# Slots and banks of a decoder layer: query part 5, three units, the router and the first batch's values

## The diff under test

- `spare_bank` replaces `in_spare_bank`. EX 7 is written to `oT_ps`; L2, and V 5 of every batch but the first, to `wo_ps`. They leave the ring of two banks. Two waits guard this.
- At slot 20, where group 4 begins, ACT and DVE handle Q 5 between the second and the third head of the softmax, not behind the fourth.
- Slots: LG 9 to 11, EX 0 12 to 13, GT 21 to 19, BI and V 5 change places (22 and 23), the gate weights and table 10 to 12, the copy of the context 9 to 10.
- First batch: one values unit at each of slots 3, 7, 11, 15, 16, 17 (V 0 to V 5); before, V 0 and V 1 at 3, V 2 at 7, V 3 at 11, V 4 at 18 and V 5 at 23.
- The key sum stays on VectorE, as before.

```diff
     8: [("Q", 3, 0), ("K", 3, 0)],
-    9: [("LG", 0, -1)],
-    11: [("V", 3, 0)],
-    12: [("K", 4, 0), ("EX", 0, -1)],
+    11: [("V", 3, 0), ("LG", 0, -1)],
+    12: [("K", 4, 0)],
+    13: [("EX", 0, -1)],
...
-    19: [("Q", 4, 0), ("EX", 6, -1)],
+    19: [("Q", 4, 0), ("EX", 6, -1), ("GT", 0, -1)],
     20: [("Q", 5, 0), ("K", 5, 0)],
-    21: [("EX", 7, -1), ("GT", 0, -1)],
-    22: [("BI", 0, -1)],
-    23: [("V", 5, 0)],
+    21: [("EX", 7, -1)],
+    22: [("V", 5, 0)],
+    23: [("BI", 0, -1)],
...
-FIRST_PLAN = {3: [("V", 0, 0), ("V", 1, 0)], 16: [], 18: [("L2", 0, 0), ("V", 4, 0)]}
+FIRST_PLAN = {3: [("V", 0, 0)], 7: [("V", 1, 0)], 11: [("V", 2, 0)], 15: [("V", 3, 0)], 16: [("V", 4, 0)],
+              17: [("V", 5, 0)], 18: [("L2", 0, 0)], 22: []}
...
-    "context": 9,
-    "gate weights": 10,
-    "gate table": 10,
+    "context": 10,
+    "gate weights": 12,
+    "gate table": 12,
...
-            return b == 0 and kind in ("Q", "K") and g == 1
+            if b == 0 and kind in ("Q", "K") and g == 1:
+                return oT_ps if kind == "Q" else wo_ps
+            if (kind, g) == ("EX", E - 1):
+                return oT_ps
+            if kind == "L2" or (kind, g) == ("V", NG + 1) and b > 0:
+                return wo_ps
+            return None
...
 (values, on PE)
+                if g == NG and b > 0:
+                    pe.wait_ge(expert_added.sem, expert_added.at(b, -1, 2 * E))
 (project, on PE, g == NG)
+                    pe.wait_ge(v_ready.sem, v_ready.at(b, off, NG + 2))
...
 (ACT, body)
+                    now = list(enumerate(units(b, s)))
                     if valued and exists(b, valued[0]):
                         oT_out(b, *valued)
+                    elif begins and g == NG:
+                        n, (kind, h, off) = now.pop(0)
+                        unit(b, bank_of(b, s, n)[:], kind, h, off)
                     if begins:
                         exponentials(b, g, 2)
...
 (DVE, body)
                     if valued and exists(b, valued[0]):
                         oT_low(b, *valued)
+                    elif begins and g == NG:
+                        n, (kind, h, off) = now.pop(0)
+                        unit(b, bank_of(b, s, n)[:], kind, h, off)
                     if begins:
                         reciprocal(b, g, 2)
...
-                        if [s, n] == AT["norm 2"]:
+                        if [s, n] == AT["norm 2"] and b > 0:
                             second_norm(b)
```

More of the change, by code:

```diff
@@ L344, in exists, with spare_bank @@
             return 0 <= b + off < B
-        def in_spare_bank(b, kind, g):
-            return b == 0 and kind in ("Q", "K") and g == 1
+        def spare_bank(b, kind, g):
+            if b == 0 and kind in ("Q", "K") and g == 1:
[5 more added lines that the diff above has]
+            return None
         OPENING = next(s for s in PLAN for kind, _, _ in PLAN[s] if kind == "L1") + 1
@@ L378, in layer @@
         RING = [(b, s, n) for b in range(B) for s in range(SLOTS) for n, (kind, g, off) in enumerate(units(b, s))
-                if not in_spare_bank(b + off, kind, g)]
+                if not spare_bank(b + off, kind, g)]
         RING.insert(0, (-1, OPENING - 1, 0))
@@ L394, in bank_of @@
             kind, g, off = units(b, s)[n]
-            if in_spare_bank(b + off, kind, g):
-                return oT_ps if kind == "Q" else wo_ps
-            return unit_ps[RING.index((b, s, n)) % 2]
+            return spare_bank(b + off, kind, g) or unit_ps[RING.index((b, s, n)) % 2]
         OWN = (slice(0, HD), slice(HD, P))
@@ L663, in unit @@
                 ps = bank_of(b, s, n)
-                if not in_spare_bank(b + off, kind, g):
+                if not spare_bank(b + off, kind, g):
                     pe.wait_ge(*bank_before(b, s, n))
@@ L952, in body @@
                         nc.scalar.activation(flat(ct_hi[:]), flat(xn[:]), ACT.Copy).then_inc(ctx_hi_ready.sem, 1)
-                    for n, (kind, h, off) in enumerate(units(b, s)):
+                    for n, (kind, h, off) in now:
                         unit(b, bank_of(b, s, n)[:], kind, h, off)
```

## The program it belongs to

```python
# self attention: rotary q and k, no mask
x = x + attn(layernorm(x), Wq, Wk, Wv) @ Wo
# cross attention: k and v from ctx, a mask by query row
dots = einsum('bhnd,bhmd->bhnm', q, k) * SCALE - (1 - mask)[:, None, :, None] * 1e6
x = x + softmax(dots) @ v @ Wout + bout
# experts: softmax(x @ Wg), the top 2, gates scaled to sum to 1
h = layernorm(x)
out = sum(gates * (h @ We + be)[top_2])
x = x + out
```

## The kernel as it stood

| | |
|---|---|
| time, median of 3 runs | 496.44 us (495.3 to 496.82) |
| profiled execution, its own time | 496.17 us |
| its span, slowest core (1) | 494.4 us; the others 486.4 to 493.8 |
| mean granted clock, core 1 / fastest core (2) | 0.965 / 0.989 |
| PE busy | 452.7 us (92%) |
| DVE / ACT / POOL busy | 337.6 (68%) / 277.7 (56%) / 181.6 us (37%) |
| chain that ended last | PE 59%, DVE 18%, ACT 12%, issue 4%, DMA 2% |

### Profiler output for the unedited kernel

How to read it: one execution, slowest core, us unless ns; L and a number is a source line. 1 busy time by engine, 2 the same in 40 slices (tenths; PEclk the granted TensorE clock), 3 DMA queues, 4 the chain that set the end, 5 groups by cost and what they waited for, 6 DMA issues and landing times.

```text
span 494.4 us, 9769 instructions; the slowest of 8 cores (486.4 to 494.4 us)
## 1 busy us (share of the span) xinstructions
PE 452.7 (92%) x3550; PEld 387.8 (78%) x3550; DVE 337.6 (68%) x1003; ACT 277.7 (56%) x812; POOL 181.6 (37%) x179
## 2 busy tenths in 40 slices
PE   7779966999999999899999999799999999799877
PEld 6658856798888777688888887698888877689675
DVE  4787945678998756366788847457788856655356
ACT  4456753988756623477666541477656651467610
POOL 2743521554764411233554420333444530333300
PEclk9879987999999999899999999799999999899999
DMA  8972220000000000000000000010000000000000
GB/s 219 290 171 85 63 80 23 3 23 23 0 3 1 12 0 7 23 23 23 1 3 1 12 0 7 0 39 26 4 2 2 11 1 5 2 23 2 1 6 21
DMA packets 13840, 15.32 MB, mean 31 GB/s; under 512 B 2016, under 2 KB 11232, under 8 KB 13792
## 3 DMA queue, kind: packets, MB, share of 16 engines
q1 hardware_dynamic: 13792, 14.70, 10.8%
HBM read 13.65 MB, written 1.05 MB: 30 GB/s over the span
## 4 chain that ended last, share of the span: by engine, by line
PE 59%; DVE 18%; ACT 12%; issue 4%; DMA 2%; POOL 1%; POOLq 0%; ACTq 0%; DVEq 0%
PE unit_ps L613 10%; PE oT_ps L793 9%; PE head_ps L768 9%; ACT probs L921 8%; PE head_ps L780 7%; PE unit_ps L601 7%; PE unit_ps L623 6%; PE wo_ps L815 6%; DVE probs L1067 2%; DVE swap L1096 2%; PE head_ps L623 2%; DMA x_in<-dram_x 2%; DVE k_sb L1112 1%; DVE x L1186 1%; DVE q_lo L1080 1%
## 5 line engine op out<-in xcount | busy, mean ns | idle before, releaser
L1377 POOL TENSOR_TENSOR probs<-probs,inv_sum 128x512 f32<-128x512 f32 x128 | 131.1, 1043 | 195.4 <-DVE inv_sum L1052 194.9
L912 ACT ACTIVATE pT<-head_ps 128x512 f32<-128x512 f32 x128 | 68.1, 598 | 53.4 <-PE head_ps L780 53.1
L921 ACT ACTIVATE probs<-probs,neg_max 128x256 f32<-128x256 f32 x128 | 63.3, 497 | 26.4 <-DVE probs L1067 26.4
L921 ACT ACTIVATE probs<-head_ps,neg_max 128x256 f32<-128x256 f32 x128 | 59.0, 482 | 25.2 <-DVE neg_max L1060 25.2
L1067 DVE TENSOR_SCALAR_CACHE_REDUCE probs<-head_ps,mask_add 128x256 f32<-128x256 f32 x128 | 54.0, 478 | 21.2 <-PE head_ps L768 21.2
L780 PE MATMUL head_ps<-ident,probs 128*128 128x128 f32 x512 | 65.9, 279 | 1.3 <-POOL probs L1377 1.3
L793 PE MATMUL oT_ps<-pT,v_sb 128*64 128x256 f32 x512 | 63.7, 391 | 0.3 <-ACT pT L912 0.3
L780 PEld LDWEIGHTS head_ps<-ident,probs 128*128 128x128 f32 x512 | 58.8, 145 | 3.7 <-POOL probs L1377 2.5
L793 PEld LDWEIGHTS oT_ps<-pT,v_sb 128*64 128x64 f32 x512 | 34.5, 139 | 23.5 <-issue 7.8
L613 PE MATMUL unit_ps<-xs_hi,w_lo 128*128 128x256 f32 x176 | 52.7, 300 | 0.0
L613 PE MATMUL unit_ps<-xs_lo,w_hi 128*128 128x256 f32 x176 | 50.0, 284 | 0.0
(11 more groups left out here) (192 smaller groups left out, 1125.6 us busy)
## 6 DMA issues: line engine op xcount, KB each, us to landing
landing<-dram_we SPq DMA_DIRECT2D x8, 256.0 KB, 3.3
landing<-dram_ckv SPq DMA_DIRECT2D x7, 256.0 KB, 6.7
landing<-dram_so SPq DMA_DIRECT2D x4, 256.0 KB, 7.6
landing<-dram_cq SPq DMA_DIRECT2D x4, 256.0 KB, 7.6
landing<-dram_co SPq DMA_DIRECT2D x4, 256.0 KB, 4.1
xn<-dram_ctx SPq DMA_DIRECT2D x4, 256.0 KB, 2.9
x_in<-dram_x SPq DMA_DIRECT2D x3, 256.0 KB, 2.7
layer_out<-x SPq DMA_DIRECT2D x3, 256.0 KB, 2.2
```

Source lines behind the costliest of these rows:

```text
L912: nc.scalar.activation(flat(pT[:, hl, :, :]), head_ps[hl][:], ACT.Copy).then_inc(pT_ready.sem, 1)
L921: last = nc.scalar.activation(dst, src, ACT.Exp, bias=neg_max[:, hl, t:t + 1], scale=1.0 if g < NG else -1.0, accum_out=row_sum[:, hl, t:t ...
L1377: nc.gpsimd.tensor_tensor(weights, weights, inv_sum[:, hl, :].unsqueeze(2).to_broadcast([P, NT, T]), ALU.mult).then_inc(probs_ready.sem, 1)
```

## Forecast, written ahead of the run

TensorE, busy 92% of the span, was taken as the bound, with only waits and slow stretches to win: 6.5 + 3 + 1.5 + 2.6 = 13.6 us, less 1.5 given back, about 12 us. Forecast 484.5 us, range 479 to 490.5.

## Timing with the edit

The edit saved 3.4% of the run time.

The changed kernel takes 479.45 us (478.83 to 479.6), the kernel before 496.63 us in the same session (495.3 to 496.98); the ratio is 0.9656, 95% interval 0.9636 to 0.9676. That is 17.2 us less; the forecast was 12 us less.

A forecast was written before the change was run, and what follows sets the result against it.

The forecast's parts named there:

- The wait of the last expert product: Group 4, batches 1 to 3: the last expert product no longer waits behind query part 5; 6.5 of 7.5 us won.
- a wait for the normalised weights: Group 4, batches 1 to 3: the next thing TensorE waits for, so 6.5 of the 7.5 us is taken.
- the bank and the earlier eviction: Last expert product in the idle context bank, query part 5 evicted after two exponentials: together 6.5 of 7.5 us.
- The clock: Half-speed work behind the waits in two batches: 2.4 and 1.65 us lost, about 4 us, of which 3 taken.
- The pair of 1.39 and 2.93 us: Same six products before and behind the wait, read as showing that the waits also cost clock.
- The router: Logits at slot 9 held up copies of the turned weights, 2.8 us in three waits; at slot 11, 1.5 us won.
- The 1.5 us set aside: Given back for gate weights at slot 12 on VectorE, near the first expert sums, and the gate turn ahead of the scores.
- The first batch: Values product out from between turn and query part 4, 1.2 us; values 5 into the second norm's wait, 1.4 us.
- values 3 is a wash: First batch: moving values 3 wins nothing, since its copy now stands just ahead of its use.
- 1.2 + 1.4 = 2.6 us won: First batch: 1.2 us before query part 4, 1.4 us from values 5 in the 3.8 us wait for the second norm.
- what was given back: 1.5 us off the gains, for the gate weights at slot 12 and the gate turn ahead of the scores.

## Review

### Why the prediction was right in direction and too small

The cause of the outcome: a projection, expert product or turn is written to one of two PSUM banks in turn (the ring), and TensorE waits until the one written two before it has been read. In slots 17 to 25 (from the residual after self attention to the sum at slot 25) of batches 1 to 3 TensorE waited for these banks, above all 2.5 us before the last expert product, until the low half of query part 5 had been taken out of its bank; and its clock fell at that wait in 15 of 24 cases (8 cores, 3 batches). The change takes units out of the ring and out of that place. On the slowest cores these slots went from 101.8 to 84.75 us in sum, 17.0 us less, where the whole span lost 16.6; the measured time fell by 17.2 us, from 496.63 to 479.45 us, where 12 us had been forecast.

1. **The wait of the last expert product: right in mechanism, mis-sized.** The forecast took 6.5 of the 7.5 us and looked at that wait alone. At full clock these slots fell by 4.04 us a batch (32.3 to 28.25), 12.1 us in three. Beside the 2.5 us there were two waits of 0.4 us for banks of the same ring, before values 4 (right behind the second norm's turn) and before the bias. Each start from rest also cost something: the same 219 instructions kept TensorE busy 28.72 us before and 27.91 after, both at full clock, which over the three waits that are gone is 0.27 us each (an estimate). The 1.0 us kept back for a wait for the normalised weights did not come: the one wait left in these slots is 0.2 us, before an expert product. This is the largest term that was too small. The waits that follow a wait in the same ring have to be counted with it.

2. **Which part does it.** The forecast named the bank and the earlier eviction together. The kernel before with the bank of the last expert product changed alone brought 31.05 us a batch (32.3 before, at full clock), since the gate turn inherited 1.1 us of the wait; with the earlier eviction alone 30.9; with the bank, and the gate turn moved ahead of query part 5, 29.5; and the changed kernel with the late eviction put back took 28.25, the same as the change itself. Bank and place of the gate turn carry 2.8 of the 4.04 us, and the eviction is a substitute for them, not an addition. The other 1.26 us lie in the banks of the second norm's turn and of values 5 and in the exchange of bias and values 5, which no run separates. Matmuls keep their program order, and only weight loads are pulled ahead of them (Trainium skill, "TensorE: Matmul & The Clock Gate", section "Step-by-step: what each phase is for"); the gate turn's inherited 1.1 us agrees.

3. **The clock: right, and near in size.** The forecast took 3 us. With the wait kept but filled with 11 matmuls that nobody reads, all 24 stretches took 32.3 us, and the kernel 492.21 us, a ratio of 0.9937 to the kernel before, about 3 us less (1.7 to 4.5): an idle wait made the falls, and they go with it. That activity is what releases the half rate is also stated in the Trainium skill, "TensorE: Matmul & The Clock Gate", section "What's actually happening"; the filled wait agrees with its 32.3 us. In the profiled execution before, the price was higher: its slowest core had a fall in all three batches, 1.2, 2.5 and 1.2 us, 4.9 in sum, where the forecast had counted two batches. The pair of 1.39 and 2.93 us from which the forecast started is not one product taken twice but the two products of equal form on either side of the wait.

4. **The router: 1.5 us forecast, 3.2 measured** from slot 25 to the next slot 17, about 1.0 us a batch. The wait for the turned weights at the scores of group 3, 0.9 us three times, is gone; the forecast kept half of it without a reason. It put the wait down to the logits at slot 9. The trace before names another holder, the gate weights at slot 10, which ScalarE handled ahead of its copies of the turned weights (batch 2, core 2; the matmuls of the logits had ended at 271.2):

```profile
271.50 1.59 DVE L1112 TENSOR_TENSOR k_sb<-rope,swap 128x512 f32<-128x512 f32 x1
273.41 0.17 DVE L1159 TENSOR_REDUCE g_nmax<-g_prob 128x2 f32<-128x16 f32 x1
273.62 0.30 ACT L885 ACTIVATE g_exp<-g_prob,g_nmax 128x8 f32<-128x8 f32 x1 [4.71 <-DVE g_nmax L1159]
274.20 2.03 ACT L912 ACTIVATE pT<-head_ps 128x512 f32<-128x512 f32 x4
```

   ScalarE sat idle 4.71 us until VectorE, behind the key's rotation, had the maximum for the gates; then came the copies (pT) for which TensorE waited. The change moved the logits, the gate weights and a first expert product together, and no run separates them. The 1.5 us set aside for the gate weights at slot 12 and for the gate turn were not spent: no wait for the expert sums grew.

5. **The first batch: the failed step.** The forecast had "values 3 is a wash", no term for values 1, and 1.2 + 1.4 = 2.6 us won; the batch became about 2 us longer (slot 25 at 102.1 instead of 99.7 us on the median core, of which 0.9 us lie before the scores of group 1, within the opening's spread between cores). Two things were missed. Values 1 at slot 3 had been free: TensorE waits there for the key sum of group 1, 3.2 us before and 4.6 us after, longer by the 1.4 us of values 1, and the scores behind it ran at half speed, in part at least, on all 8 cores (3.35 to 3.79 us), where two of the 8 had run them at full clock before (2.00 us). And values 3, now just before its use, holds the context product for 0.7 us. With values 1 to 3 put back and all else as changed, both are gone, the stretch from those scores to slot 25 was 1.9 us shorter on the median core (0.8 against another execution with the same first batch up to slot 20) and the kernel took 475.94 us. The second half of the batch did not pay either. The time from the turn of the second norm to the start of query part 4 did shrink, from 3.3 to 2.3 us on the median core, but TensorE then rested where it had worked. Query part 4 took 2.9 us on six of the 8 cores (2.3 and 2.5 on the others) instead of 1.8 to 2.1, and the scores behind it 2.9 us instead of 1.7 on six, all at half speed in part or in whole. From slot 17 to slot 25 the first batch went from 28.35 to only 28.17 us.

The sum, on the slowest cores: -17.0 (forecast -9.5), -3.2 (-1.5), +3.7 (-2.6), 0 for what was given back (+1.5), and -0.1 behind the last of these slots: -16.6 against -12.1. That the total stayed inside the range, near its lower end, is luck in part: the first batch, forecast with the wrong sign, gave back some of what the other terms had too little of.

### What to carry to other kernels

When a unit waits for a bank of a ring, ask who stands next in the ring: freeing one unit hands the wait to the next, so free or move both. Count a TensorE wait at its length, plus the small waits of the same ring, plus the half-speed work behind it on the slowest core. Work that stands in a wait on another engine is free; before moving it, look for the wait that it fills, since leaving it empty costs its time elsewhere and perhaps the clock as well. And look at which instruction of the engine in between held a result up, not at the unit that feeds it.

### What was not expected of the hardware

The cost of a fall of the clock came in steps. Before, slots 17 to 25 took 32.3 us (9 of 24), 33.5 us (14) or 34.8 us (1), and nothing between, with granted clocks of 1.00, 0.95 and 0.90. A wait of 2.5 us had a fall behind it in 15 of 24 cases; with the last expert product's bank alone changed, the wait of 1.1 us left still had one behind it in 3 of 24; with the earlier eviction alone, the waits of 0.5 and 0.8 us left had none. The step is not one figure for every kernel: with the bank alone, the three falls cost 1.6 us (one) and 3.1 us (two), at the same granted clocks of 0.95 and 0.90. Why they cost more there is open.
